# Two transformer blocks on one core: the last 32 of 160 features of the fp32 products in row bands

## The diff under test

hB, F1B (the tail of the gate's weights) and the scale columns of the tail become 128 rows high, and the zero rows go. The norm puts the tail four times, in the four bands of 32 rows, by eight fp32 products with the identity where two transposes stood. The tails of the projections' weights are loaded twice, that of the gate's four times. The two products of a step go to two banks, and the two tails, each of 32 rows, are issued one behind the other from different row bands. Steps of gate and projection take a pair of banks. The planner's assumed durations (gate 1.7 to 1.3, projections 1.7 to 1.3 and 1.1 to 0.85) and its weights change, so the order of tasks changes too. Output products (out3) keep their zero rows.

```diff
@@ -167,10 +168,10 @@
     add("columns", 1, [("SP", 9.9, 2.0), ("PE", 0.2, 0), ("ACT", 0.4, 0)], ("columns", 0))
     for b in range(B):
         norm(0, b, ("norm", (0, b - 1)) if b else ("columns", 0))
-        add("projk", (0, b), [("PE", 1.7, 0), ("ACT", 0.5, 0), ("DVE", 1.7, 0)], ("norm", (0, b)),
+        add("projk", (0, b), [("PE", 1.3, 0), ("ACT", 0.5, 0), ("DVE", 1.7, 0)], ("norm", (0, b)),
             ("projk", (0, b - 1)))
         add("sendk", (0, b), [("SP", 0.45, 3.4)], ("projk", (0, b)), ("columns", 1))
...
@@ -437,6 +438,12 @@
     return n(key) if callable(n) else n
 
 
+def tail_rows(j, half):
+
+    r = DB * (2 * (j % 2) + half)
+    return slice(r, r + DB)
+
+
 def by_chunk(l, b):
 
...
@@ -447,14 +454,17 @@
     return key[0] >= 2 and not key[1]
 
 
+PAIRED = ("score", "exp", "projq", "projk", "projv", "gate")
+
+
 class Banks:
 
 
 
 
 
-    USES = {"columns": 1, "context": 1, "ctxk": 1, "ctxv": 1, "norm": 1, "projq": 1, "projk": 1, "projv": 1,
-            "quant": 1, "maxrow": 1, "maxturn": 2, "turn": 2, "lrow": 2, "wmax": 1, "out1": 3, "out2": 1, "out3": 1, "gate": 1, "down": 1, "rows": 1,
+    USES = {"columns": 1, "context": 1, "ctxk": 1, "ctxv": 1, "norm": 1, "projq": 2, "projk": 2, "projv": 2,
+            "quant": 1, "maxrow": 1, "maxturn": 2, "turn": 2, "lrow": 2, "wmax": 1, "out1": 3, "out2": 1, "out3": 1, "gate": 2, "down": 1, "rows": 1,
             "pv": 1, "score": slots, "exp": slots}
 
...
@@ -537,7 +547,7 @@
         x = sb("x", [128, NT, D])
         xn = sb("xn", [128, NT, D])
         hA = sb("hA", [128, T])
-        hB = sb("hB", [KP, T])
+        hB = sb("hB", [128, T])
         E = sb("E", [128, RING, 512])
         kx_rg = sb("kx_rg", [128, H * B * M], BF16)
...
@@ -669,6 +679,16 @@
             i = banks_of.of[stage, key][0]
             return bank[:, i:i + 2, :]
 
+        def chunks(stage, key):
+            if stage == "ctxk":
+                return bank_of(stage, key)[0:CH, :].rearrange("p (c t) -> p c t", c=2)
+            return pair_of(stage, key)[0:CH, :, 0:N]
+
+        def tiles(stage, key):
+            if stage in ("ctxk", "ctxv"):
+                return bank_of(stage, key)[:, 0:2 * D].rearrange("p (k d) -> p k d", k=2)
+            return pair_of(stage, key)[:, :, 0:D]
+
         def take(e, stage, key, k=0):
...
@@ -760,8 +780,6 @@
                 for lo, hi in ((32, 64), (64, KP)):
                     link(g.memset(o[lo:hi, :], 0.0))
                 link(g.memset(o[32:33, :], 1.0))
-            for lo, hi in ((32, 64), (64, KP)):
-                link(g.memset(F1B[lo:hi, :], 0.0))
             link(g.memset(am[:, :, :, :], 0.0))
 
...
-                sp.dma_start(WB[0:DB, i, :], t[names[i]][128:D, :]).then_inc(done, 16)
+                for r in range(0, DB if i in (3, 5, 9, 11) else 2 * DB, DB):
+                    sp.dma_start(WB[r:r + DB, i, :], t[names[i]][128:D, :]).then_inc(done, 16)
 
             for k, i in enumerate((1, 0)):
                 sp.dma_start(rawA[:, k, :], t[names[i]][0:128, :]).then_inc(w_in[k], 16)
-                sp.dma_start(rawB[:, k, :], t[names[i]][128:D, :]).then_inc(w_in[k], 16)
...
-                sp.dma_start(F1B[0:DB, :], w1[128:D, :]).then_inc(ff_in[l], 16)
+                for r in range(4):
+                    sp.dma_start(F1B[DB * r:DB * r + DB, :], w1[128:D, :]).then_inc(ff_in[l], 16)
                 sp.dma_start(F2[:, :, :], w2.rearrange("(j p) d -> p j d", p=128)).then_inc(ff_in[l], 16)
 
...
@@ -947,31 +971,36 @@
                     pe.wait_ge(xn_in, xn_no["xn", key] + 1)
                     for k in range(2):
                         turn(p[:, 128 * k:128 * k + 128], xn[:, 2 * b + k, 0:128], ident[:, :])
-                        last = turn(p[0:DB, 256 + 128 * k:384 + 128 * k], xn[:, 2 * b + k, 128:D], ident[:, :])
+                        for r in range(0, 128, DB):
+                            last = mm(p[r:r + DB, 256 + 128 * k:384 + 128 * k], xn[:, 2 * b + k, 128:D], ident[:, :],
+                                      start=True, stop=True)
                     last.then_inc(bank_full, 1)
                 elif stage in ("projq", "projk") and key[0] < 2:
                     a, b = key
                     if b == 0:
-                        pe.wait_ge(made_w, 1 + a)
                         pe.wait_ge(by_head_in, 1 if stage == "projk" else 2 + 2 * a)
                     drained(pe, "norm", (a, b))
                     i = 4 if a else (0 if stage == "projq" else 1)
+                    ps = [p, take(pe, stage, key, 1)]
                     for c in range(2):
-                        o = p[0:CH, N * c:N * c + N]
-                        mm(o, WA[:, i, CH * c:CH * c + CH], hA[:, b * N:b * N + N], start=True, stop=False)
-                        last = mm(o, WB[:, i, CH * c:CH * c + CH], hB[:, b * N:b * N + N], start=False, stop=True)
-                    last.then_inc(bank_full, 1)
+                        mm(ps[c][0:CH, 0:N], WA[:, i, CH * c:CH * c + CH], hA[:, b * N:b * N + N], start=True, stop=False)
+                    for c in range(2):
+                        r = slice(DB * c, DB * c + DB)
+                        mm(ps[c][0:CH, 0:N], WB[r, i, CH * c:CH * c + CH], hB[r, b * N:b * N + N],
+                           start=False, stop=True).then_inc(bank_full, 1)
                 elif stage in ("projq", "projk", "projv"):
                     a, b = key
                     i = {"projq": 0, "projk": 1, "projv": 2}[stage] + 6 * (a // 2) + 4 * (a % 2)
                     if b == 0:
-                        pe.wait_ge(*((load_in[a], 16 * 6) if a else (w_in[2], 16 * 2)))
+                        pe.wait_ge(*((load_in[a], 16 * (9, 7)[a - 2]) if a else (w_in[2], 16 * 3)))
                     drained(pe, "norm", (3 * (a // 2) + a % 2, b))
+                    ps = [p, take(pe, stage, key, 1)]
+                    toks = [slice((2 * b + k) * 128, (2 * b + k + 1) * 128) for k in range(2)]
                     for k in range(2):
-                        s = slice((2 * b + k) * 128, (2 * b + k + 1) * 128)
-                        mm(p[:, D * k:D * k + D], hA[:, s], WA[:, i, :], start=True, stop=False)
-                        last = mm(p[:, D * k:D * k + D], hB[:, s], WB[:, i, :], start=False, stop=True)
-                    last.then_inc(bank_full, 1)
+                        mm(ps[k][:, 0:D], hA[:, toks[k]], WA[:, i, :], start=True, stop=False)
+                    for k in range(2):
+                        r = slice(DB * k, DB * k + DB)
+                        mm(ps[k][:, 0:D], hB[r, toks[k]], WB[r, i, :], start=False, stop=True).then_inc(bank_full, 1)
                 elif stage == "ctxk":
                     drained(pe, "context", 0)
...
@@ -1191,14 +1220,17 @@
                 elif stage == "gate":
                     l, b, j = key
                     if j == 0:
-                        pe.wait_ge(ff_in[l], 16 * (5 if l == 0 else 3))
+                        pe.wait_ge(ff_in[l], 16 * (8 if l == 0 else 6))
                         drained(pe, "norm", (3 * l + 2, b))
                         pe.wait_ge(made, 3)
                     tok = slice(N * b, N * b + N)
-                    for o, c in ((0, j), (N, FC + j)):
-                        mm(p[:, o:o + N], F1A[:, 128 * c:128 * c + 128], hA[:, tok], start=True, stop=False)
-                        last = mm(p[:, o:o + N], F1B[:, 128 * c:128 * c + 128], hB[:, tok], start=False, stop=True)
-                    last.then_inc(bank_full, 1)
+                    ps = [p, take(pe, stage, key, 1)]
+                    for k, c in enumerate((j, FC + j)):
+                        mm(ps[k][:, 0:N], F1A[:, 128 * c:128 * c + 128], hA[:, tok], start=True, stop=False)
+                    for k, c in enumerate((j, FC + j)):
+                        r = tail_rows(j, k)
+                        mm(ps[k][:, 0:N], F1B[r, 128 * c:128 * c + 128], hB[r, tok], start=False, stop=True
+                           ).then_inc(bank_full, 1)
                 elif stage == "down":
                     l, b = key
...
-                    A(hB[0:DB, s], p[0:DB, N:2 * N], ACT.Identity, scale=cols2[:, 2 * i:2 * i + 1],
+                    A(hB[:, s], p[:, N:2 * N], ACT.Identity, scale=cols2[:, 2 * i:2 * i + 1],
                       bias=cols2[:, 2 * i + 1:2 * i + 2]).then_inc(*done)
                 elif stage in ("projq", "projk", "ctxk") and (key if stage == "ctxk" else key[0]) < 2:
...
@@ -1383,10 +1419,6 @@
                 link(V.bn_stats(st[:, tile, :], x[:, tile, :]))
                 V.bn_aggr(mv[:, tile, :], st[:, tile, :]).then_inc(var_in[tile // 2], 1)
 
-            for lo, hi in ((32, 64), (64, KP)):
-                V.memset(WB[lo:hi, 0:3, :], 0.0)
-                last = V.memset(hB[lo:hi, 0:N], 0.0)
-            last.then_inc(made_w, 1)
             dve.wait_ge(x_in[0], 16)
             for tile in range(2):
...
-                            V.memset(hB[lo:hi, N:T], 0.0)
-                            last = V.memset(WB[lo:hi, 3:12, :], 0.0)
```

(61 more changed lines are left out.)

35 lines of the change are left out of this document (18 added, 17 removed), and 2 rows, old and new, of the table ADVANTAGE.

## The program it belongs to

```python
B, N, D, M, H, FF = 4, 256, 160, 64, 20, 640

def block(x, ctx):
    h1 = layer_norm(x) ; x = attn(h1, h1, q1, k1, v1) @ o1 + b1 + x     # a = 0, 2
    h2 = layer_norm(x) ; x = attn(h2, ctx, q2, k2, v2) @ o2 + b2 + x    # a = 1, 3
    h3 = layer_norm(x)
    a, g = split(h3 @ ff_w1 + ff_b1)                                    # 160 -> 2 x 640
    return a * gelu(g) @ ff_w2 + ff_b2 + x
```

## Baseline

| what | before |
|---|---|
| median of 3 runs | 586.23 us (586.17 to 589.85) |
| profiled execution: time, span | 589.04 us, 587.3 us |
| TensorE busy | 469.2 us (80%), 3929 records |
| weight loads busy | 324.0 us (55%) |
| VectorE, ScalarE, GpSimd busy | 344.4, 300.5, 66.6 us |
| mean granted clock of TensorE | 0.843 |
| chain that ended last | PE 55%, DVE 23%, ACT 10%, issue 7% |
| TensorE busy from 210 to 240 us, clock | 27.88 of 30 us, 0.94 |
| all gate records: L1199 and L1200 | 160 of 48.2 us and 160 of 47.7 us |
| all projection records: L961 and L962, L972 and L973 | 18.3 and 17.4 us, 18.3 and 18.0 us |
| all norm transposes: L949 and L950 | 48 of 14.1 us and 48 of 13.5 us |

### Profiler output for the unedited kernel

One profiled execution on the slowest core, in us unless ns is written; L12 is line 12 of the kernel. 1 busy time (PEld: TensorE's weight loads), 2 busy tenths in 40 slices (PEclk: granted clock), 3 DMA queues, 4 the chain that ended last, 5 costly groups with the idle time before them and its releaser, 6 DMA issues.

```text
span 587.3 us, 10383 instructions
## 1 busy us (share of the span) xinstructions
PE 469.2 (80%) x3929; PEld 324.0 (55%) x3929; DVE 344.4 (59%) x697; ACT 300.5 (51%) x513; POOL 66.6 (11%) x108
## 2 busy tenths in 40 slices
PE   3657767879899898898655988868999479689998
PEld 1434444656568697787412333334447466458887
DVE  6689915777537362355999553066674793565422
ACT  3310183527584626632403777779994238695221
POOL 5481000000001042022000000000011300001000
PEclk9976898989999998999955686755557689799999
DMA  3367642334230200003000000000000000000000
GB/s 97 63 125 178 158 92 30 59 77 71 55 72 1 69 4 1 1 1 84 2 1 1 1 1 1 2 1 1 2 1 1 1 3 1 1 2 1 13 11 23
DMA packets 17036, 19.22 MB, mean 33 GB/s; under 512 B 2156, under 2 KB 14796, under 8 KB 16988
## 3 DMA queue, kind: packets, MB, share of 16 engines
q1 hardware_dynamic: 16860, 18.56, 14.2%
q0 software_dynamic: 128, 0.00, 0.0%
HBM read 14.45 MB, written 3.85 MB: 31 GB/s over the span
## 4 chain that ended last, share of the span: by engine, by line
PE 55%; DVE 23%; ACT 10%; issue 7%; DMA 2%; POOL 2%; SPq 0%; ACTq 0%; DVEq 0%; POOLq 0%
PE bank L1143 7%; ACT E L1308 7%; DVE k_rg L1541 7%; PE bank L1199 6%; PE bank L1200 6%; PE bank L1211 5%; DVE mx L1541 3%; PE bank L1088 3%; PE bank L1168 3%; PE bank L1056 3%; PE bank L1136 3%; PE bank L1097 3%; PE bank L1188 2%; PE bank L1105 2%; PE bank L1189 2%
## 5 line engine op out<-in xcount | busy, mean ns | idle before, releaser
L1308 ACT ACTIVATE E<-bank,qs 128x1024 f32<-128x1024 f32 (+1 forms) x120 | 109.6, 986 | 18.9 <-PE bank L1088 14.4
L1541 DVE TENSOR_REDUCE mx<-bank 128x4 f32<-128x1024 f32 (+1 forms) x60 | 59.0, 1036 | 17.7 <-PE bank L1056 17.7
L1541 DVE TENSOR_REDUCE k_rg<-bank 128x4 f32<-128x1024 f32 (+1 forms) x60 | 58.9, 1043 | 15.3 <-PE bank L1042 14.6
L732 POOL TENSOR_SCALAR ve<-mv 128x2 f32<-128x2 f32 x24 | 5.9, 248 | 464.1 <-DVE mv L1384 464.0
L1308 ACT ACTIVATE E<-bank 128x1024 f32<-128x1024 f32 (+1 forms) x60 | 48.9, 883 | 11.9 <-PE bank L1097 7.4
L1563 DVE TENSOR_SCALAR kx_rg<-E 128x1024 bf16<-128x1024 f32 (+1 forms) x60 | 35.5, 604 | 24.1 <-ACT E L1308 19.4
L1199 PE MATMUL bank<-hA,F1A 128*128 128x256 f32 x160 | 48.2, 382 | 0.2 <-ACT hB L1257 0.2
L1200 PE MATMUL bank<-hB,F1B 96*128 96x256 f32 x160 | 47.7, 378 | 0.0
L1275 ACT COPY Q<-bank 128x768 bf16<-128x768 bf16 x28 | 22.0, 808 | 45.5 <-PE bank L1017 45.5
L1017 PE MATMUL bank<-identb,Q 128*128 128x128 bf16 x280 | 25.8, 254 | 20.5 <-DVE Q L1494 8.5
L1088 PE MATMUL bank<-Q 11*128 11x256 bf16 x320 | 33.9, 372 | 10.1 <-ACT E L1308 5.2
(11 more groups left out here) (200 smaller groups left out, 885.9 us busy)
## 6 DMA issues: line engine op xcount, KB each, us to landing
Q<-q_parts SPq DMA_DIRECT2D x24, 240.0 KB
q_parts<-k_rg SPq DMA_DIRECT2D x8, 240.0 KB, 3.7
k_rg<-k_parts SPq DMA_DIRECT2D x8, 160.0 KB
k_parts<-k_rg SPq DMA_DIRECT2D x5, 240.0 KB, 2.6
k_rg<-k_parts SPq DMA_DIRECT2D x4, 240.0 KB
k_rg<-k_parts SPq DMA_DIRECT2D x8, 80.0 KB
F1A<-in_L_xattn_ff_w SPq DMA_DIRECT2D x1, 640.0 KB, 6.2
F1A<-in_L_xattn_Wff SPq DMA_DIRECT2D x1, 640.0 KB, 4.3
```

The source lines that it names most:

```text
L1308: A(E[:, i % RING:i % RING + n, :], src, ACT.Exp, scale=SCALE if a < 2 else qs[:, a - 2, 8:9]).then_inc(*done)
L1541: V.tensor_reduce(dst, src, X, ALU.max, negate=True).then_inc(*release(stage, key))
```

## On the chip

Change in run time: +2.0%.

The changed kernel takes 598.99 us, the median of four runs (594.69 to 603.0), against 586.2 us before: a ratio of 1.0197, 95% interval 1.0143 to 1.0251. It is slower, by some 12 us. The profiled execution took 597.14 us with a span of 595.4 us (587.3 us before), and TensorE is busy longer with more records.

What follows compares the result with a forecast made beforehand. TensorE was taken to set the pace where the change acts most. Gates 16, projections 5 and memsets 2.5, less norms 8 and bank waits 1, gave 14.5 us saved, so 572 us, 8 in 10 between 560 and 583.

Steps and rivals of the forecast that it cites:

- The gate step: Feed-forward gates: two tails cost as much as one, 1.74 to 1.30 us; 40 steps give 17 us, 16 on the path.
- The projections: Twelve 256-column projections save 5 us, twenty of 160 columns 5 us; perhaps 5 us of it on the path.
- The norms: Two tail transposes become eight fp32 products: 0.5 us more for each of 24 norms, 12 us, 8 on the path.
- Pairs of banks: Two banks in place of one for gates and projections cost 1 us in waits.
- The memsets: Memsets of WB on the chain become shorter and those of hB go: 2.5 us saved.
- The way to slower: Two fp32 records of one tail hold back the other, nothing overlaps: 595 us; slower by over 1% got 0.05.

Runs made afterwards that it cites:

- short gate tails: The kernel before, with the gate's tail products over 32 rows instead of 96, same banks and order, no pairing: 622.87 us, ratio 1.0521.

## Looking back

### Why the prediction was wrong

The prediction was 572 us, 14.5 us faster. The kernel took 598.99 us, a ratio of 1.0197 (1.0143 to 1.0251) to before.

**The gate step, said to fall from 1.74 to 1.30 us: the step that failed first.** The forecast let the two tails of a step cost as much as one and put the changes around them at nothing. The step fell to 1.69 us. That the two tails run side by side was right: their records start 7 ns apart, and the four tail records make two passes (an fp32 product is two records, each a pass of its 256 columns). The Trainium skill, "TensorE: Matmul & The Clock Gate", section "The mechanism", describes such overlap of products at different row positions, and this trace agrees. But two changes, 2 x 0.197 us, ate 0.39 of the 0.43 us that the pair saved. Forty steps gave 2 us instead of 17. The evidence used for the 1.30 was a group of sixteen fp32 records in four column bands that took 1.00 us. It was read as cheap records, but it held the price: four passes of 0.216 us make 0.86, and the rest is the change. The same could be read where products in column bands stand ahead of a gate step in the kernel before: the first pair of the gate takes 0.54 us there instead of 0.43. (The other group used, sixteen records in row bands in 1.24 us, ran at a granted clock of 0.50, and the eight records in 0.98 us that it was held against ran at 1.00, so the two times can't be compared as they stand.)

**The projections, said to give 10 us on TensorE, 5 on the path.** A 256-column step went from 1.73 to 1.55 us at its fastest, 12 x 0.18 = 2 us; a 160-column one from 1.09 to 1.11 us, a small loss, as the two passes of 160 columns saved (0.27 us) are worth less than two changes. Together 2 us.

**The norms, 12 us more on TensorE, 8 on the path: under-sized.** A norm went from 0.46 to 1.23 us, 0.77 more in place of 0.5, 18 us in all. Sixteen records in column bands took less than the 1.0 us forecast: 0.36 us for the eight of one tile, 0.71 for both. The four changes of shape around them were not in the sum; by the starts they are 0.58 of the 0.77 us. With one transpose of features 32 to 159 in place of the products, which puts other features than the tail into three of the four bands, the changed kernel ran at a ratio of 1.0071 (1.0027 to 1.0114), so they cost 1.3%, 7 us, of the slowdown. The same products put into the kernel before cost 1.8% (ratio 1.0182, 1.0088 to 1.0276), and in the changed kernel walked in the old order 3.1% (ratio 1.0421 against 1.0109).

**Pairs of banks, said to cost 1 us: under-sized.** The kernel before, given pairs of banks and nothing else, took 595.22 us, ratio 1.0156 (1.0067 to 1.0245), 9 us more. In the profiles, which differ by 5.0 us, 2.1 us had gathered before 336 us, with longer waits of the projections for their banks. Another 4.6 us were lost in a stretch without any such step, where the clock was lower (next paragraph), and 1.7 us came back later.

**The clock, not in the sum.** In one stretch of the second block's self-attention, without norm, projection or gate, 276 records of TensorE took 25.3 us before (336 to 361 us of the profile) at a mean granted clock of 0.87, between its levels of 1.2 and 2.4 GHz. In the changed kernel they took 30.4 us at 0.55, with one transpose in the norm 31.4 at 0.50, with pairs alone 29.9 at 0.54, with the new order alone 29.3 at 0.65. So 5 of the 8 us that lie between the profiles of before and after came from here; up to this stretch the two were level. With short gate tails the stretch took 25.8 us, so the 31 us of that kernel owe next to nothing to it; with the norm's products put into the kernel before it took 28.5, which is 3.2 us of that kernel's 11, and 1.9 us came back within 30 us. One profile was taken of each kernel. No run moved the kernel in time without changing its products, its order or its banks, so it stays open whether the change lowers the clock there or whether the kernel before was lucky in where its work fell.

**The memsets, 2.5 us: right in kind, somewhat small.** VectorE got to its later memsets 3.3 us earlier, 8.15 us instead of 11.49. No run takes them by themselves.

**The way to slower, named at 595 us.** The size was near, the mechanism was not: the two records of a tail do not hold back the other tail.

**The order of tasks was left out of the sum.** It is not the cause. The new order costs the old products 1.3% (ratio 1.0132, 1.0054 to 1.021), but the changed kernel in the old order is at 1.0421, 2.2% worse than in the new one. The new order was made for pairs of banks and shorter steps, and may take back part of what the norms cost: with one transpose in place of their products the two orders are at 1.0109 (old) and 1.0071 (new), and the intervals overlap, so the gain shows only where the norm's products are.

**How far it adds up.** In the old order the parts fit: pairs +1.6%, norm products +3.1%, and the rest, paired tails and memsets, 1.0109 - 1.0156 = -0.5% where 7 us (1.2%) were to be expected from the records; the intervals of the two ratios leave room for that. In the new order single parts cannot be added, as order and products act on each other. And each part of one or two per cent holds an unknown share of the clock: why the new order costs the old products time stays open, but in its profile it was 0.8 us ahead when the stretch of self-attention began and 3.2 us behind when it ended.

### What to carry to other kernels

Count the changes of product shape on TensorE before splitting a short product into bands: a change costs 0.14 to 0.2 us here, so a pair of small products must save more than two of them, or several pairs must stand behind one change. Zero rows that keep all products on the whole height can be the cheaper way: taking them away cost this kernel 5%. When two profiles differ by a few microseconds, lay them side by side and look where the distance grows, with the granted clock beside it: here most of it grew where nothing had been changed. When a change makes steps claim two buffers instead of one, measure that alone.

### What the runs showed of the hardware

- A change between a 128-row and a 32-row fp32 product cost 0.19 to 0.20 us at the full clock: 0.093 us ahead of the first record of the new shape and 0.104 us behind it. Without a change, 256 columns passed every 0.216 us.
- Two fp32 products of 32 rows in different row bands started 7 ns apart, and both of their records overlapped fully: four records in the time of two.
- A weight load of 32 rows by 128 columns took 182 ns, one of 128 rows 190 ns. The Trainium skill, "TensorE: Matmul & The Clock Gate", section "LDWEIGHTS (loading the stationary operand)", says that columns and not rows set this time, and the trace agrees.
- Between transposes of 128 columns and fp32 products in four column bands a change cost 0.14 to 0.15 us. Transposes `128*128` and `128*32` in turn, and products of 128 and 96 rows in turn, cost nothing extra (0.11 and 0.216 us a record).
- Eight fp32 records of 32 columns by 128 in four column bands took 0.36 us, from 559.48 to 559.84, change of shape included.
- The same 276 records of TensorE took 25.3 us at a mean granted clock of 0.87, 30.4 us at 0.55 and 31.4 us at 0.50.
